# Graph attention and quantised FFN on one core: GpSimd instead of VectorE makes the negated row mean of a layer norm

## What was changed

VectorE's `tensor_scalar` for `mvn` goes. GpSimd makes `mvn` with a `tensor_scalar` of its own in `rows_scale`, ahead of the power, behind two more waits and a no-op.

```diff
@@ aggregate (VectorE)
                 dve.wait_ge(A_mv, 2 * u + 2)
-                V.tensor_scalar(mvn[par][:], mv[par][:, :, 0], -1.0, None, ALU.mult)
                 if k is None:
                     V.tensor_scalar(tR[par][:], mv[par][:, :, 1], 1.0 + EPS, EPS * EPS, ALU.mult, ALU.add).then_inc(R_in, 1)
@@ rows_scale (GpSimd)
                 par = u % 2
                 pool.wait_ge(R_in, u + 1)
+                pool.wait_ge(A_mv, 2 * u + 2)
+                at_least(pool, R_s, u - 1)
+                pool.nop(nofuse=True)
+                G.tensor_scalar(mvn[par][:], mv[par][:, :, 0], -1.0, 0.0, ALU.mult, ALU.add)
                 G.tensor_tensor(R[par][:], tR[par][:], neghalf[:, 0:2], ALU.pow).then_inc(R_t, 1)
                 pool.wait_ge(R_t, u + 1)
                 G.tensor_tensor(Rm[par][:], mvn[par][:], R[par][:], ALU.mult).then_inc(R_s, 1)
```

## What the kernel has to compute

```python
# x (10000, 512) f32, 2500 edges (src, dst), dst sorted; H = 8 heads, DFF = 32
h = layernorm(x)
q, k, v = h @ Wq, h @ Wk, h @ Wv
e = einsum(k[src], q[dst]) / 8
attn = softmax of e over the edges of each dst
a = segment_sum(attn * v[src], dst)
y = layernorm(h + a @ Wo) * ln1_g + ln1_b
f = relu(y @ W1 + b1) @ W2 + b2
x = x + layernorm(y + f) * ln2_g + ln2_b
x = x + bitlinear_ffn(layernorm(x))    # int8 activations, ternary weights, hidden size 32
```

## The kernel as it stood

| | before |
|---|---|
| median of 3 executions | 709.69 us (709.54 to 710.36) |
| profiled execution, its own time | 708.69 us |
| its span | 707.0 us |
| PE busy | 593.2 us (84%) |
| DVE busy | 584.8 us (83%) |
| POOL busy | 507.6 us (72%) |
| ACT busy | 469.2 us (66%) |
| chain that ended last, by engine | PE 48%, issue 15%, DVE 15%, POOL 10%, ACT 9% |
| chain, POOL L865 (scatter) and ACT L718 (`edge_norm`) | 2% each |

### Its profile

How to read it: one execution, slowest core, us unless ns; L and a number is a source line. 1 busy time by engine, 2 the same in 40 slices (tenths; PEclk the granted TensorE clock), 3 DMA queues, 4 the chain that set the end, 5 groups by cost and what they waited for, 6 DMA issues and landing times.

```text
span 707.0 us, 12023 instructions
## 1 busy us (share of the span) xinstructions
PE 593.2 (84%) x3238; PEld 426.7 (60%) x3238; DVE 584.8 (83%) x1500; ACT 469.2 (66%) x1003; POOL 507.6 (72%) x605
## 2 busy tenths in 40 slices
PE   2599989989999899899899989998569999999520
PEld 1487776766777667667767767776345555555310
DVE  5636798998999988989979979789879989989761
ACT  0226597686886886776868858777566676776740
POOL 7256777888888888778787878587657767767531
PEclk9999999999999999999999989999779999999855
DMA  3712212232132232232321321134223333341101
GB/s 112 224 60 86 67 56 88 75 107 74 61 105 75 94 106 85 88 96 70 96 83 60 105 74 60 59 110 148 86 75 106 105 128 111 100 146 59 61 30 52
DMA packets 27047, 63.32 MB, mean 90 GB/s; under 512 B 6589, under 2 KB 11845, under 8 KB 26958
## 3 DMA queue, kind: packets, MB, share of 16 engines
q0 software_dynamic: 16640, 51.96, 22.7%
q1 hardware_dynamic: 10358, 10.84, 5.0%
HBM read 37.02 MB, written 21.01 MB: 82 GB/s over the span
## 4 chain that ended last, share of the span: by engine, by line
PE 48%; issue 15%; DVE 15%; POOL 10%; ACT 9%; DVEq 1%; DMA 0%; ACTq 0%; POOLq 0%
PE bank L1110 17%; PE bank L1153 9%; PE bank L1030 5%; PE bank L1012 4%; PE bank L1050 3%; DVE sb L430 2%; POOL out_dram L865 2%; ACT sb L718 2%; DVE sb L386 2%; ACT sb L635 2%; PE bank L1039 2%; PE bank L1129 2%; DVE sb L376 1%; DVE sb L524 1%; ACT sb L642 1%
## 5 line engine op out<-in xcount | busy, mean ns | idle before, releaser
L1110 PE MATMUL bank<-sb 128*128 128x256 f32 x640 | 152.3, 394 | 0.7 <-ACT sb L723 0.7
L1110 PEld LDWEIGHTS bank<-sb 128*128 128x128 f32 x640 | 123.1, 197 | 18.9 <-ACT sb L723 1.1
L856 POOL DMA_INDIRECT sb<-in_x_dram,sb x80 | 86.4, 1080 | 28.8 <-issue 28.0
L865 POOL DMA_INDIRECT out_dram<-sb x80 | 82.4, 1031 | 32.7 <-issue 28.0
L829 POOL TENSOR_TENSOR sb<-sb 128x1024 f32<-128x1024 f32 x40 | 94.4, 2361 | 6.0 <-DVE sb L376 6.0
L635 ACT ACTIVATE sb<-sb 128x512 int16<-128x512 f32 x80 | 60.5, 804 | 40.7 <-POOL sb L841 40.6
L834 POOL TENSOR_TENSOR sb<-sb 128x6 f32<-128x6 f32 x41 | 57.1, 1394 | 40.9 <-DVE sb L402 40.5
L1030 PE MATMUL bank<-sb 128*96 128x256 f32 x320 | 84.8, 412 | 0.7 <-issue 0.7
L665 ACT ACTIVATE sb<-bank,sb 128x256 f32<-128x256 f32 x160 | 76.4, 554 | 2.9 <-PE bank L1012 2.9
L1129 PE MATMUL bank<-sb 128*128 128x256 f32 x320 | 75.9, 386 | 0.0
L1153 PE MATMUL bank<-sb 128*128 128x512 f32 x160 | 75.1, 602 | 0.0
(11 more groups left out here) (189 smaller groups left out, 1202.1 us busy)
## 6 DMA issues: line engine op xcount, KB each, us to landing
sb<-sb SPq DMA_DIRECT2D x10, 512.0 KB, 3.2
sb<-in_x_dram,sb POOLq DMA_INDIRECT x120, 3.5
out_dram<-sb POOLq DMA_INDIRECT x80, 2.8
sb<-in_L_gnn_Wk_dram SPq DMA_DIRECT2D x1, 1024.0 KB, 6.2
sb<-in_L_gnn_Wq_dram SPq DMA_DIRECT2D x1, 1024.0 KB, 5.2
sb<-in_L_gnn_Wv_dram SPq DMA_DIRECT2D x1, 1024.0 KB, 5.3
sb<-in_L_gnn_Wo_dram SPq DMA_DIRECT2D x1, 1024.0 KB, 6.3
sb<-in_dst_dram SPq DMA_DIRECT2D x1, 390.6 KB
```

Of the source, the lines that this page charges most:

```text
L856: G.indirect_dma_start(xin[par][:, j, :], None, x[:, :], bass.IndirectOffsetOnAxis(ap=rows_i[:, 2 * u + j:2 * u + j + 1], axis=0)).then_in ...
L865: G.indirect_dma_start(out[:, :], bass.IndirectOffsetOnAxis(ap=sct_i[:, 2 * u + j:2 * u + j + 1], axis=0), res[par][:, j, :], None, bounds ...
L1110: last = T.matmul(EB[m % 2][:, side * ROWS:(side + 1) * ROWS], w[:, k, m * P:(m + 1) * P], hT[:, side, k, :], start=(k == 0), stop=(k == K ...
```

## Expected

No engine alone was the bound, but the chain through TensorE, VectorE, GpSimd and ScalarE in ten attention iterations. 2.4 us lost on GpSimd less about 1.0 us won on VectorE gave +1.4 us: 711.1 us, range 708.2 to 713.8.

## Measured

New time over old: 1.0088, so slower.

The changed kernel took 714.66 us (median of 8, 712.43 to 717.0) against 709.62 us (8, 705.29 to 713.38): a ratio of 1.0088, with a 95% interval of 1.0056 to 1.0119. It is slower by 0.9%, about 5 to 6 us. Ratios and intervals here come from all fast runs and not from two medians, so the two can differ by 0.3%, and two slow runs (1489.88 us of the kernel before, 1203.4 us of the kernel without VectorE's operation) count in none. The profiled execution took 714.61 us; its span is 712.5 us, 5.5 us over the 707.0 us of before.

The account below looks back on a forecast made before the run.

Parts of the forecast that it names:

- GpSimd's fixed order: First step of an attention iteration: power, products, gather, scatter, edge scale, then ScalarE's edge norm; delay before the power paid in full.
- the exposed ones: Attention iterations in which the chain seems to pass GpSimd: some seven to ten of ten, counted as 8.
- 0.3 us was summed: First step of an attention iteration: GpSimd's results were to come about 0.3 us later.
- an operation of 0.23 us: GpSimd's new tensor_scalar ahead of the power, its time taken from the like operation of the edge scale.
- less than 0.1 us back: VectorE's argument of the power was to come about 0.1 us earlier, or less, without its negated mean.
- a negated mean of 0.76 us: VectorE's removed operation once took 0.76 us, ending with GpSimd's large add; its next tensor_scalar would inherit that wait.
- The waits and the no-op: Ahead of GpSimd's power: up to 0.3 us more, judged from a DMA issue, taken as 0.15 us.
- 1.0 us won by VectorE: Last step of an attention iteration: its negated mean leaves the chain, 8 x 0.12 us, about 1.0 us won.
- Nothing moves: Ten steps of the output projection: GpSimd has slack and TensorE sets the pace, so no change in time.
- the delay was put at 2.4 us: GpSimd's later results in first steps of attention iterations: 8 x 0.3 us, 2.4 us lost.

## Looking back

### Why the prediction was wrong

The cause of the measured outcome is the operation that GpSimd got between the arrival of the power's argument and the end of the product `Rm`. Added by itself, with VectorE's operation kept, it gave the whole loss: 716.09 us against 709.47 us, ratio 1.011 (1.0071 to 1.0149). With the same operation put ahead of the wait for the argument the kernel took 707.84 us, ratio 0.9993 (0.9962 to 1.0024). In that slot it takes 0.56 us instead of 0.19 in the 16 of 40 units in which a large VectorE operation with two SBUF inputs is under way, and in the attention iterations the results of GpSimd are what ScalarE waits for.

Where the change acts. The prediction took GpSimd's fixed order, from the power in the first of an attention iteration's three steps to ScalarE's edge norm, as a part of the iteration in which a delay is paid in full. That was right in the main. This leg, from the end of the power's argument to the start of the edge norm, went from 10.26 to 10.79 us in the mean of the last seven iterations, 3.7 us in all, so 0.53 us of the 0.65 us by which `Rm` came later there was paid. With the operation moved behind the power it was less: 0.19 us of 0.44 us. The inputs of GpSimd's edge scale were ready 3.4 us before it began, and 3.9 us after the change, so it is GpSimd's order that it waits for. The iterations were taken at 35 to 40 us each and the exposed ones at eight; the last seven take 48 to 51 us each, and the loss arises in them.

The size of the delay. This is the step that failed: 0.3 us was summed from an operation of 0.23 us, 0.15 us for waits and less than 0.1 us back. In the mean of the first 29 units `Rm` came 0.51 us later, and 0.65 us later in first steps (2.03 against 1.38 us in the mean of the seven). The tensor_scalar takes 0.56 us, not 0.19, in the 16 units where it begins during one of VectorE's two L385 operations (128x512, 0.74 us each, one behind the other), and the power behind it then meets the second: 1.22 us. Before the change the power met the first (1.17 us in 17 units), so one more wait was added. The prediction saw VectorE wait for GpSimd (a negated mean of 0.76 us) and did not ask who waits for whom the other way round, though the power's 1.14 us in one row beside 0.71 us in most others said it. The waits and the no-op were taken at 0.15 us, from a DMA issue that sat 0.59 us behind such waits; the like issue at 327.22 us of the same trace sat 0.16 us. Put in alone they delayed the power's start by 0.09 us, `Rm` by 0.07 us, and the time by nothing measurable (707.75 us, ratio 1.0004).

What VectorE gives back. The prediction counted 1.0 us won by VectorE and took it off the loss to come to 711.1 us (708.2 to 713.8). With VectorE's operation removed and nothing put in its place (the negation is left out) the kernel took 708.54 us, ratio 1.0007 (0.9974 to 1.0039). A gain of 1.0 us lies within that interval, but none was shown.

The projection steps. "Nothing moves" was right. There `Rm` comes 0.15 us later behind the statistics (1.79 us against 1.64 us), and the units keep their distance: 5.74 us late at the thirtieth power, 5.61 us at the fortieth.

What was missing. The sum had no term for TensorE's clock, nor for any other growth outside GpSimd's leg. The leg explains 3.7 us of the 5.5 us between the two profiled spans (712.5 and 707.0 us); the rest of the iteration grew by 0.27 us, 1.9 us in seven. In that part fall three more stretches in which TensorE's clock is at 1.2 GHz, nine against six. Within the kernel before, iterations with none, one and two stretches took 48.4, 49.7 and 50.7 us in the mean, about 1.2 us a stretch, so three would be 3.5 us as an estimate, more than the rest grew. In the prediction's terms: the delay was put at 2.4 us and its leg grew by 3.7 us, the 1.0 us won was not there, and 1.9 us came where the sum had nothing.

The clock is not the whole of it. At a mean clock of 0.936 the kernel before took 710.09 and 710.23 us and the changed kernel 712.43 to 714.71 us; at 0.931 it was 713.25 to 713.40 us against 715.98 us. A straight line of time over clock through the 39 runs of the kernel before leaves the eight of the changed kernel 3.4 us above it in the mean, as an estimate, out of 5.8 us between the means. The other 2.4 us go with the lower clock (0.9334 against 0.9385 in the mean).

That the delay brings the lower clock is likely, but how it would do so is not shown. In the profiled executions of the eight kernels, every one in which `Rm` came 0.48 us or more late had nine to thirteen stretches, and every one in which it came at most 0.07 us late had six; but other executions of the kernel before fell to a mean clock of 0.926 with no change at all. With the operation moved behind the power the leg grew only by 0.19 us (1.3 us in seven), the rest by 0.72 us (5.0 us), with ten stretches. There `Rm` came 0.72 us later in third steps too (2.08 against 1.36 us), which lie in that rest, so how its loss divides stays open. No run held the clock fixed, and none had the operation in this slot at 0.19 us throughout, so what it costs there without the held-up units is not measured.

The Trainium skill (SBUF — State Buffer, SBUF: two separate sides) says that the second engine to come waits for the whole instruction of the first. The trace agrees: a tensor_scalar that began 0.16 us into VectorE's operation took 0.64 us and ended 0.05 us after it.

### What to carry to other kernels

A small operation moved to GpSimd costs what its slot costs, not what it takes alone: between the value that comes last and the GpSimd operations that depend on it, beside VectorE operations with two SBUF inputs, 0.19 us became 0.56 us, and the next operation met the next conflict. Behind the power it fared no better (716.73 us). If such work must be done there, put it ahead of the wait for the value that comes last. Here that order, with the same instructions, cost nothing. And look at both the longest and the median duration of the neighbours in the slot before summing.

### What the runs showed that was not expected

With the same instructions on TensorE, a small delay on GpSimd goes with other falls of TensorE's clock. In the profiled executions the first fall after 100 us comes at 167 or 168 us in four kernels, all with late `Rm`, and at 285 to 287 us in the four others. Around 165 us the windows of 2 us look almost alike (window, its length, TensorE's busy time; the granted clock is the third number from the end). Before:

```profile
164.00:166.00 2.00, 1.16 (x3) 0.41 (x3) 1.97 (x4) 1.91 (x6) 1.53 (x3) 1.00 0.00 0
166.00:168.00 2.00, 1.76 (x11) 1.49 (x12) 1.90 (x8) 1.97 (x7) 1.70 (x2) 1.00 0.61 154
168.00:170.00 2.00, 2.00 (x11) 1.74 (x11) 1.96 (x5) 1.50 (x4) 1.39 (x3) 1.00 0.64 240
```

After:

```profile
164.00:166.00 2.00, 1.10 (x3) 0.35 (x3) 1.97 (x5) 1.91 (x6) 1.52 (x3) 1.00 0.00 0
166.00:168.00 2.00, 1.88 (x11) 1.55 (x12) 1.88 (x8) 1.97 (x8) 1.70 (x2) 0.88 0.62 158
168.00:170.00 2.00, 2.00 (x7) 1.53 (x6) 1.98 (x4) 1.45 (x4) 1.39 (x3) 0.50 0.59 236
```

TensorE was busy for 1.16 and 1.10 us of the 2 us ahead, and only in the second case did it work on at half clock. Why there and not here is not settled. It also varies between runs of one kernel: those of the kernel before go from 705.39 us at a mean clock of 0.942 to 713.45 us at 0.926, the eight of the changed kernel from 712.43 us at 0.936 to 717.0 us at 0.929.
